# Scans from PSUM, the attention output projected ahead of its check, gates multiplied into centred values, and later residual sums in a three-layer perceiver kernel

## The chip, the cores and the metric

The kernel runs on one core of a Trainium2 chip (trn2). The metric is device time in microseconds, the median of several executions. One more execution is taken with a profiler; all durations of instructions come from that one.

The engines that matter are PE (TensorE, matrix products; PEld is its weight load), DVE (VectorE), ACT (ScalarE), POOL (GpSimd) and SP, which starts DMAs here. They run independently and wait for each other through semaphores. Products land in PSUM, which has 8 banks of 512 fp32 columns for each of 128 partitions; everything else lies in SBUF.

## The reference

The input `x` has 32 sequences of 64 tokens with 128 features, and `ctx` has 32 contexts of 1601 rows with 96 features. All is fp32. Three layers follow each other:

```python
x = x + xattn(layernorm(x), ctx)     # 16 heads of 8, softmax over 1601 keys, then @ Wo + bo
x = x + gla_block(layernorm(x))      # gated linear attention and a gated feed-forward layer
x = x + slot_ffn(layernorm(x))       # routing to 64 slots, slot update, slot attention, read-out

# gla_block(x), per head: a state S of 8x8, stepped along the 32 sequences' axis
xb = rmsnorm(x, scale1)
S = a_t[:, None] * S + k_t[:, None] * v_t[None, :];   o_t = q_t @ S
o = (o - mean(o)) / sqrt(var(o) + 1e-5)               # per head
x = x + (o * silu(xb @ wog.T + bog)) @ wo.T
x = x + (silu(n @ w_gate.T) * (n @ w_up.T)) @ w_down.T,   n = rmsnorm(x, scale2)
```

If the softmax of the cross attention gives a NaN anywhere, the whole attention is replaced by a uniform one.

## The kernel before

Everything after the attention works on arrays of 128 features by 2048 tokens (a "slot" of a large SBUF tile, the arena), in 4 chunks (c) of 512 tokens. Each engine has its own program, written out by hand with waits on counted semaphores, so the order of lines is the order of work on that engine.

**Attention** takes the first 581 us. Its last steps on DVE are in `dve_gather`: the reciprocal of the softmax sums (L535), three tests that the sums are in range, and then the product that writes the attention's output AT. `all_rows` then reduces the tests to a number; PE sums it over partitions (L914) and DVE casts it into `flag` (L659). Every engine loads the flag into a register and branches: if a sum was out of range, a slow general path runs (`g_pe`, `g_dve`). Otherwise DVE adds the value bias to AT (L1209), PE multiplies by Wo into banks 4 to 7 (the first `gemm`, L687), and DVE adds the output bias and the residual (L1213, into X).

**A norm** (`norm_pe`, `norm_act`, `norm_dve`) is: PE centres with a product (L253), DVE copies the result to SBUF (L284), ACT squares it, PE averages the squares (L232), ACT takes the root, DVE the reciprocal (L289), PE spreads that over the partitions (L245), DVE multiplies (L294). The RMS norms are the last five steps alone. After the root of the second one, DVE adds a constant (L342) and takes the reciprocal.

**The gated scan.** The state of 8x8 per head is worked off in 8 rounds (v) for the 8 value columns. PE computes v, the gate's hidden layer g1, keys gk, the gate's second layer g2 and queries gq, one product per chunk each. DVE splits v into three bf16 parts, SP stacks them with 12 DMAs, and ACT turns g2 into the decay (slot 7) with a sigmoid. Then for each round and chunk:

- PE spreads value column v over a head's rows (`pe_values_out`, L696), into PSUM bank c;
- DVE multiplies it by the keys (`dve_kv`, L715), from PSUM into SBUF;
- DVE runs the recurrence over the tokens (`dve_scan`, L722), from two SBUF inputs, decay and product, into one of two state buffers;
- POOL (chunks 0 to 2) or DVE (chunk 3) multiplies the state by the queries (`query_state`, L730);
- PE sums that over each head (`pe_head_sum`, L707), accumulating over the rounds in banks 4 to 7.

The output is then normed per head ("normo": into slot 6), multiplied by the output gates (L1247, slot 8) into slot 9, and projected by `gemm` with g_wo. DVE adds the residual (L1251, into slot 10); from it goes the second RMS norm and, on POOL, the sum with X (L861), which the feed-forward layer's last addition needs. POOL then clears a buffer for the third layer (L864).

`tensor_tensor_scan(out, a, b, 0.0, mult, add)` computes state = a * state + b along the free axis. In `gemm`, `ready` and `free` name semaphores that are waited for ahead of each chunk.

## Time and profile before

| | |
|---|---|
| median of 3 runs | 900.53 us (897.66 to 901.66) |
| profiled execution, its own time | 900.05 us |
| its span, first to last instruction | 898.3 us |
| mean granted TensorE clock | 0.966 of full |
| busy: PE, PEld | 805.9 us (90%), 549.1 us (61%) |
| busy: DVE, ACT, POOL | 508.0 us (57%), 494.8 us (55%), 79.9 us (9%) |

Busy shares are averages over stages with different limits. All times below count from the span's start. "L715" is line 715 of the kernel before. A note in brackets at the end of a timeline row is how long the engine had been idle before it and what released it; "issue" means that nothing the profile shows did. The timeline merges neighbouring instructions of one kind, and a matrix product of 512 fp32 columns is two instructions on PE.

### The profile page before, as it was taken

The numbers are of one execution on the slowest core, as the hardware profiler recorded it, in microseconds if no ns is written. First come the engines' busy times: TensorE is split into PE (matmuls) and PEld (weight loads), VectorE is DVE, ScalarE is ACT, GpSimd is POOL, SyncE is SP. The second block draws the span as 40 slices with busy tenths as digits, with TensorE's granted clock in tenths as the row PEclk, the third lists the DMA queues.
The fourth block names the chain that finished last, engine by engine and source line by source line (L and its number), as shares of the span: only waits on it lengthen the run. The fifth ranks groups of instructions, "written<-read, shape, count | busy, mean of one in ns | idle before, by whom it ended". The sixth has DMA issues, their size and how long they took to land.

```text
span 898.3 us, 35351 instructions
## 1 busy us (share of the span) xinstructions
PE 805.9 (90%) x15910; PEld 549.1 (61%) x15910; DVE 508.0 (57%) x832; ACT 494.8 (55%) x557; POOL 79.9 (9%) x70
## 2 busy tenths in 40 slices
PE   6799999999999999999999999779766779958977
PEld 2457577787677777677777778545212354447456
DVE  4765745645535645545644644255999663463573
ACT  1266677777777777777777777726100222332522
POOL 2000000000000000000000000000333220000000
PEclk9999999999999999999999999979888899988989
DMA  7374354544443544444454453004000000000001
GB/s 225 93 266 124 103 160 127 173 138 131 144 131 116 165 138 124 151 137 130 146 154 123 135 163 119 3 3 71 0 0 0 1 0 1 0 1 1 1 0 47
DMA packets 62047, 84.11 MB, mean 94 GB/s; under 512 B 6992, under 2 KB 57680, under 8 KB 61520
## 3 DMA queue, kind: packets, MB, share of 16 engines
q1 hardware_dynamic: 61904, 81.89, 29.6%
q8 instruction: 127, 2.08, 1.0%
q14 instruction: 16, 0.13, 0.1%
HBM read 26.78 MB, written 1.05 MB: 31 GB/s over the span
## 4 chain that ended last, share of the span: by engine, by line
PE 65%; DVE 15%; issue 5%; SPq 1%; ACT 1%; DMA 1%; POOL 0%; DVEq 0%; ACTq 0%
PE PS L450 15%; PE PS L372 10%; PE PS L486 9%; PE PS L362 9%; PE PS L687 4%; PE PS L245 3%; DVE arena L722 3%; DVE arena L715 2%; PE PS L232 2%; PE PS L253 2%; PE PS L962 2%; PE PS L956 2%; PE PS L958 2%; PE PS L423 1%; DVE k_parts L382 1%
## 5 line engine op out<-in xcount | busy, mean ns | idle before, releaser
L525 ACT ACTIVATE arena<-PS 128x1024 f32<-128x1024 f32 (+1 forms) x416 | 402.5, 1021 | 151.3 <-PE PS L486 151.0
L450 PE MATMUL PS<-arena 128*32 128x128 f32 x6656 | 228.3, 273 | 3.0 <-issue 2.9
L450 PEld LDWEIGHTS PS<-arena 128*32 128x32 f32 x6656 | 188.0, 110 | 46.4 <-issue 38.5
L413 DVE COPY arena<-PS 128x512 f32<-128x512 f32 (+1 forms) x128 | 74.0, 589 | 164.1 <-PE PS L372 164.1
L486 PE MATMUL PS<-arena 64*128 64x128 f16 (+1 forms) x3328 | 131.4, 218 | 3.7 <-ACT arena L525 2.0
L486 PEld LDWEIGHTS PS<-arena 64*128 64x128 f16 (+1 forms) x3328 | 94.1, 95 | 47.3 <-issue 25.0
L362 PE MATMUL PS<-arena,WA 96*32 96x512 f32 (+1 forms) x1024 | 108.3, 520 | 10.6 <-DMA arena<-ctx_t 8.2
L372 PE MATMUL PS<-WA,arena 96*32 96x128 f32 (+1 forms) x3264 | 114.3, 276 | 2.9 <-issue 0.7
L372 PEld LDWEIGHTS PS<-WA,arena 96*32 96x32 f32 (+1 forms) x3264 | 83.9, 109 | 16.4 <-DVE k_parts L384 5.0
L430 POOL TENSOR_TENSOR arena<-arena,WA 128x512 f16<-128x512 f32 x32 | 33.3, 1041 | 513.9 <-PE PS L450 484.8
L382 DVE TENSOR_SCALAR arena<-PS,WA 128x512 f16<-128x512 f32 x64 | 40.5, 633 | 40.8 <-PE PS L362 40.7
L382 DVE TENSOR_SCALAR k_parts<-PS,WA 128x512 f16<-128x512 f32 x64 | 40.5, 633 | 32.5 <-PE PS L362 32.5
L722 DVE TENSOR_TENSOR_SCAN arena<-arena 128x512 f32<-128x512 f32 x32 | 55.1, 1723 | 0.0
L362 PEld LDWEIGHTS PS<-arena,WA 96*32 96x32 f32 x1024 | 23.8, 109 | 45.8 <-issue 19.3
L687 PE MATMUL PS<-arena,WB 128*128 128x512 f32 x96 | 43.0, 596 | 2.0 <-DVE arena L1247 1.4
L1104 ACT COPY arena<-PS 128x512 f32<-128x512 f32 x4 | 2.3, 586 | 73.3 <-PE PS L707 73.3
L384 DVE SCALAR_TENSOR_TENSOR arena<-PS,WA,arena 128x512 f16<-128x512 f32 x64 | 40.7, 636 | 2.3
L384 DVE SCALAR_TENSOR_TENSOR k_parts<-PS,WA,k_parts 128x512 f16<-128x512 f32 x64 | 40.7, 636 | 2.3
L245 PE MATMUL PS<-stat,back 128*128 128x128 f32 x224 | 28.2, 288 | 10.0 <-DVE stat L289 4.6
L245 PEld LDWEIGHTS PS<-stat,back 128*128 128x128 f32 x224 | 27.1, 202 | 11.4 <-DVE stat L289 5.5
L687 PEld LDWEIGHTS PS<-arena,WB 128*128 128x128 f32 x96 | 17.7, 190 | 23.3 <-issue 17.7
L696 PEld LDWEIGHTS PS<-arena,spread 96*128 96x128 bf16 x32 | 3.2, 99 | 47.0 <-DVE arena L715 45.5
(186 smaller groups left out, 739.2 us busy)
## 6 DMA issues: line engine op xcount, KB each, us to landing
arena<-ctx_t SPq DMA_DIRECT2D x32, 600.4 KB, 5.1
arena<-arena SPq DMA_DIRECT2D x140, 128.0 KB, 2.3
arena<-k_parts SPq DMA_DIRECT2D x128, 128.0 KB, 3.4
arena<-arena SPq DMA_DIRECT2D x64, 144.2 KB, 2.1
arena<-k_parts SPq DMA_DIRECT2D x64, 144.2 KB, 2.6
WB<-w_b SPq DMA_DIRECT2D x1, 3402.5 KB, 14.2
X<-x_t SPq DMA_DIRECT2D x1, 1024.0 KB, 9.1
X<-x_q SPq DMA_DIRECT2D x1, 1024.0 KB, 6.9
```

Source lines behind the costliest of these rows:

```text
L245: mm = PE.matmul(ps[:, bank, k * n:(k + 1) * n], matrix[:, at:at + P], stats[:, 0:n], start=True, stop=True)
L362: mm = PE.matmul(ps[cols, bank, 0:n], w("x_wk")[:, cols], ctx_sb[u][:, k0:k0 + n], start=True, stop=True)
L372: mm = PE.matmul(ps[m:m + rows, bank, o:o + P], ctx_sb[u][:, k0 + m:k0 + m + rows], w("x_wv"), start=True, stop=True)
L382: V.tensor_scalar(hi, ps[:, bank, 0:n], bias("x_bk"), None, ALU.add).then_inc(s["k_high"], 1)
L384: V.scalar_tensor_tensor(lo, ps[:, bank, 0:n], bias("x_bk"), hi, ALU.add, ALU.subtract)\
L413: return V.tensor_copy(v_sb[u][0:rows, 4 * g:4 * g + n, :, 0:16], ps[0:rows, bank, 0:n * P].rearrange("p (n h m) -> p n h m", n=n, h=PAIRS))
L430: return G.tensor_tensor(q_bd[u], q_stack[:, :, bass.ds(b * NQ, NQ)].unsqueeze(2).broadcast_to([P, 4, 2, NQ]), w("row_mask").unsqueeze(1). ...
L450: mm = PE.matmul(ps[32 * c:32 * c + 32, 4 + u, r * P:(r + 1) * P], v_sb[u][0:rows, i, h, :], p_sb[buf][0:rows, h * P:(h + 1) * P], start=( ...
L486: mm = PE.matmul(ps[0:rows, 2 * par + half, g * P:(g + 1) * P], k_stack[u][part, g, k0:k0 + rows], q_bd[u][part, g, :, :].rearrange("p e q ...
L525: A.activation(p_sb[P_RING[NB * u + i]][0:rows, :].rearrange("p (a n) -> p a n", a=2), ps[0:rows, 2 * par:2 * par + 2, :], ACT.Exp, scale= ...
L687: PE.matmul(ps[0:rows, banks + c, :], weight, chunk(src, c), start=True, stop=True)\
L722: V.tensor_tensor_scan(chunk(states[v % 2], c), chunk(slot(7), c), chunk(slot(9 + v % 2), c), 0.0, ALU.mult, ALU.add).then_inc(s["scan"], 1)
```

## The change

- `dve_kv` writes its product in place into PSUM bank c, and `dve_scan` reads it from there. `pe_values_out` for the next round now waits for the scan of that bank. All query products go to POOL (`pool_query`). The head sums are issued one chunk behind the values products.
- Ahead of the loop, PE's order is v, g1, g2, then per chunk the key product and the first values product, then queries, then per chunk the output gates' product and round 1's values product. The key copies move from ACT to DVE, between the first steps of the scan. The 12 DMAs count on one semaphore for each chunk. Two tiny ACT instructions call for the tables of Silu and Sigmoid earlier.
- The attention output is written ahead of the three tests. PE multiplies it by Wo (into banks 0 to 3) ahead of the flag's product. The value bias goes through Wo by itself as one column (`xo_bias`), and DVE's pass that added it to AT is gone. The general path repeats the projection.
- In the head norm, DVE multiplies the centred values by the gates while it would wait for the root (`gate_centred`); the norm's last product then writes the gated output into slot 9.
- POOL's residual sums wait for the end of the second RMS norm.

```diff
-            "normo": (slot(6), slot(6), slot(7), slot(11), "head_"),
+            "normo": (slot(6), slot(9), slot(7), slot(11), "head_"),
...
-                V.tensor_tensor(chunk(dst, c), chunk(centred, c), ps[:, c, :], ALU.mult).then_inc(s["norm_ready"], 1)
+                if scaled is not None:
+                    dve.wait_ge(s["gated"], c + 1)
+                V.tensor_tensor(chunk(dst, c), chunk(centred if scaled is None else scaled, c), ps[:, c, :], ALU.mult)\
+                    .then_inc(s["norm_ready"], 1)
...
-                if u == 1:
-                    pe.wait_ge(s["fin_out"], j + 1)
+                if u == 1 and j:
+                    pe.wait_ge(s["sum_step"], 4 * j)
...
+                PE.matmul(ps[:, 1, 0:1], w("x_wo"), bias("x_bv"), start=True, stop=True).then_inc(s["xo_bias"], 1)
...
+            dve.wait_ge(s["sum_step"], 4 * j + 1)
+            V.tensor_tensor(by_time(AT[:, :])[:, bass.ds(2 * j, 2), :], num.rearrange("p (u q) -> p u q", u=2),
+                            recip.rearrange("p (u q) -> p u q", u=2), ALU.mult).then_inc(s["fin_out"], 1)
             V.tensor_scalar(okay_a, den, SUM_LOW, None, ALU.is_ge).then_inc(s["sum_step"], 1)
             dve.wait_ge(s["sum_step"], 4 * j + 2)
             V.scalar_tensor_tensor(okay_b, den, SUM_HIGH, okay_a, ALU.is_le, ALU.mult).then_inc(s["sum_step"], 1)
             dve.wait_ge(s["sum_step"], 4 * j + 3)
             V.tensor_tensor(okay, okay, okay_b, ALU.mult).then_inc(s["sum_step"], 1)
-            V.tensor_tensor(by_time(AT[:, :])[:, bass.ds(2 * j, 2), :], num.rearrange("p (u q) -> p u q", u=2),
-                            recip.rearrange("p (u q) -> p u q", u=2), ALU.mult).then_inc(s["fin_out"], 1)
...
+                dve.wait_ge(s["xo_bias"], 1)
+                V.tensor_tensor(xo_bias, ps[:, 1, 0:1], bias("x_bo"), ALU.add).then_inc(s["xo_bias"], 1)
...
+                pe.wait_ge(v_stacked[c], 16 * 3)
             else:
-                pe.wait_ge(s["kv"], gla_count(v - 1, c))
+                pe.wait_ge(s["scan"], gla_count(v - 1, c))
             PE.matmul(ps[:, c, :], spread[:, (v % 2) * P:(v % 2 + 1) * P], chunk(v_stack[v // 2], c),
                       start=True, stop=True).then_inc(s["vv_ps"], 1)
         def pe_head_sum(pe, v, c):
-            if c < QS_POOL:
-                pe.wait_ge(s["qs"], QS_POOL * v + c + 1)
-            else:
-                pe.wait_ge(s["qs_dve"], v + 1)
+            pe.wait_ge(s["qs"], gla_count(v, c))
...
+            if v == 0:
+                dve.wait_ge(s["gk"], c + 1)
+            V.tensor_tensor(ps[:, c, :], ps[:, c, :], chunk(slot(5), c), ALU.mult).then_inc(s["kv"], 1)
+        def dve_scan(dve, v, c):
+            dve.wait_ge(s["kv"], gla_count(v, c))
+            if v == 0:
+                dve.wait_ge(s["gla_step"], 3 + 3 * NC + c)
             if v >= 2:
-                dve.wait_ge(s["scan"], gla_count(v - 2, c))
-            V.tensor_tensor(chunk(slot(9 + v % 2), c), ps[:, c, :], chunk(slot(5), c), ALU.mult).then_inc(s["kv"], 1)
-        def dve_scan(dve, v, c):
-            dve.wait_ge(s["kv"], gla_count(v, c))
+                dve.wait_ge(s["qs"], gla_count(v - 2, c))
+            V.tensor_tensor_scan(chunk(states[v % 2], c), chunk(slot(7), c), ps[:, c, :], 0.0,
+                                 ALU.mult, ALU.add).then_inc(s["scan"], 1)
+        def pool_query(pool, v, c):
+            pool.wait_ge(s["scan"], gla_count(v, c))
             if v >= 2:
-                dve.wait_ge(*((s["qs"], QS_POOL * (v - 2) + c + 1) if c < QS_POOL else (s["qs_dve"], v - 1)))
-            V.tensor_tensor_scan(chunk(states[v % 2], c), chunk(slot(7), c), chunk(slot(9 + v % 2), c), 0.0,
-                                 ALU.mult, ALU.add).then_inc(s["scan"], 1)
-        def query_state(queue, engine, v, c, done):
-            queue.wait_ge(s["scan"], gla_count(v, c))
-            if v >= 2:
-                queue.wait_ge(s["osum_ps"], gla_count(v - 2, c))
-            engine.tensor_tensor(chunk(QS[v % 2], c), chunk(slot(4), c), chunk(states[v % 2], c), ALU.mult)\
-                .then_inc(s[done], 1)
+                pool.wait_ge(s["osum_ps"], gla_count(v - 2, c))
+            G.tensor_tensor(chunk(QS[v % 2], c), chunk(slot(4), c), chunk(states[v % 2], c), ALU.mult)\
+                .then_inc(s["qs"], 1)
...
-                    sp.dma_start(v_target(a, c), chunk(v_parts[a], c)).then_inc(s["v_stacked"], 16)
+                    sp.dma_start(v_target(a, c), chunk(v_parts[a], c)).then_inc(v_stacked[c], 16)
...
-            pool.wait_ge(s["gq"], NC)
             for v in range(D):
-                for c in range(QS_POOL):
-                    query_state(pool, G, v, c, "qs")
-            for c in range(NC):
-                pool.wait_ge(s["x2"], c + 1)
+                for c in range(NC):
+                    if v == 0:
+                        pool.wait_ge(s["gq"], c + 1)
+                    pool_query(pool, v, c)
+            for c in range(NC):
+                pool.wait_ge(s["rms_ready"], 2 * NC)
                 G.tensor_tensor(chunk(X, c), chunk(X, c), chunk(slot(10), c), ALU.add).then_inc(s["x12"], 1)
-            pool.wait_ge(s["qs"], QS_POOL * D)
-            pool.wait_ge(s["qs_dve"], D)
+            pool.wait_ge(s["qs"], NC * D)
...
             pe.wait_ge(s["wb_rest"], 16)
+            pe.wait_ge(s["fin_out"], HALF + 1)
+            gemm(pe, w("x_wo"), AT, 0, "xo_ps")
             pe.wait_ge(s["worst"], 1)
-            PE.matmul(ps[0:1, 5, 0:1], okay_min, w("ones")[:, 0:1], start=True, stop=True).then_inc(s["count_ps"], 1)
+            PE.matmul(ps[0:1, 7, 0:1], okay_min, w("ones")[:, 0:1], start=True, stop=True).then_inc(s["count_ps"], 1)
             pe.wait_ge(s["flag_ready"], 1)
             f = pe.value_load(flag[0:1, 0:1])
             with pe.If(f < P):
                 with pe.Fori(0, B) as b:
                     g_pe(pe, b)
                 pe.wait_ge(s["worst"], 2)
-                PE.matmul(ps[0:1, 5, 1:2], real_min, w("ones")[:, 0:1], start=True, stop=True)\
+                PE.matmul(ps[0:1, 7, 1:2], real_min, w("ones")[:, 0:1], start=True, stop=True)\
                     .then_inc(s["count_ps"], 1)
                 PE.matmul(ps[:, 4, 0:B], w("x_wv"), ctx_mean, start=True, stop=True).then_inc(s["count_ps"], 1)
-            gemm(pe, w("x_wo"), AT, 4, "xo_ps", ready="ao")
+                pe.wait_ge(s["g_at"], 1)
+                gemm(pe, w("x_wo"), AT, 0, "xo_ps")
             norm_pe(pe, "norm2", lambda c: pe.wait_ge(s["x1"], c + 1))
             rms1_pe(pe)
             gemm(pe, w("g_wv"), slot(3), 4, "v_ps", ready=lambda c: (s["rms_ready"], c + 1))
             gemm(pe, w("g_wg1"), slot(3), 0, "g1_ps")
-            gemm(pe, w("g_wk"), slot(3), 4, "gk_ps", ready=lambda c: (s["gla_step"], 3 + 3 * c))
             gemm(pe, w("g_wg2"), slot(2), 0, "g2_ps", ready="g1", free="g1")
+            for c in range(NC):
+                pe.wait_ge(s["gla_step"], 3 + 3 * c)
+                PE.matmul(ps[:, 4 + c, :], w("g_wk"), chunk(slot(3), c), start=True, stop=True)\
+                    .then_inc(s["gk_ps"], 1)
+                pe_values_out(pe, 0, c)
             gemm(pe, w("g_wq"), slot(3), 4, "gq_ps", free="gk")
-            pe.wait_ge(s["v_stacked"], 16 * V_COPIES)
-            for c in range(NC):
-                pe_values_out(pe, 0, c)
-            gemm(pe, w("g_wog"), slot(3), 4, "og_ps", free="gq")
-            for c in range(NC):
+            for c in range(NC):
+                pe.wait_ge(s["gq"], c + 1)
+                PE.matmul(ps[:, 4 + c, :], w("g_wog"), chunk(slot(3), c), start=True, stop=True)\
+                    .then_inc(s["og_ps"], 1)
                 pe_values_out(pe, 1, c)
-            for v in range(D):
-                for c in range(NC):
-                    pe_head_sum(pe, v, c)
-                    if v + 2 < D:
-                        pe_values_out(pe, v + 2, c)
+            for n in range(NC * D):
+                if NC <= n < NC * (D - 1):
+                    pe_values_out(pe, n // NC + 1, n % NC)
+                if n >= 1:
+                    pe_head_sum(pe, (n - 1) // NC, (n - 1) % NC)
+            pe_head_sum(pe, D - 1, NC - 1)
             norm_pe(pe, "normo", lambda c: pe.wait_ge(s["o"], c + 1))
-            gemm(pe, w("g_wo"), slot(9), 4, "wo_ps", ready="gated")
+            gemm(pe, w("g_wo"), slot(9), 4, "wo_ps", ready=lambda c: norm_ready("normo", c))
...
+            A.activation(roots[:, 8:9], eps[:, 0:1], ACT.Silu)
...
-            for c in range(NC):
-                act.wait_ge(s["gk_ps"], c + 1)
-                A.copy(chunk(slot(5), c), ps[:, 4 + c, :]).then_inc(s["gk"], 1)
             act.wait_ge(s["gla_step"], 1)
+            A.activation(roots[:, 7:8], eps[:, 0:1], ACT.Sigmoid)
...
-            for c in range(NC):
-                V.tensor_scalar(chunk(AT, c), chunk(AT, c), bias("x_bv"), None, ALU.add).then_inc(s["ao"], 1)
-            dve.wait_ge(s["x_again"], 16)
+                V.sem_inc(s["g_at"], 1)
+                dve.wait_ge(s["xo_ps"], 2 * NC)
+            dve.wait_ge(s["xo_bias"], 2)
+            dve.wait_ge(s["x_in"], 32)
             for c in range(NC):
                 dve.wait_ge(s["xo_ps"], c + 1)
-                V.scalar_tensor_tensor(chunk(X, c), ps[:, 4 + c, :], bias("x_bo"), chunk(X, c), ALU.add, ALU.add)\
+                V.scalar_tensor_tensor(chunk(X, c), ps[:, c, :], xo_bias, chunk(X, c), ALU.add, ALU.add)\
...
-            dve.wait_ge(s["decay"], NC)
-            dve.wait_ge(s["gk"], NC)
-            V.memset(slot(7).rearrange("p (q t) -> p q t", t=B)[:, :, 0:1], 0.0).then_inc(s["gla_step"], 1)
-            dve.wait_ge(s["gla_step"], 3 + 3 * NC)
+            def keys_out(c):
+                dve.wait_ge(s["gk_ps"], c + 1)
+                V.tensor_copy(chunk(slot(5), c), ps[:, 4 + c, :]).then_inc(s["gk"], 1)
+                dve.wait_ge(s["decay"], c + 1)
+                V.memset(chunk(slot(7), c).rearrange("p (q t) -> p q t", t=B)[:, :, 0:1], 0.0)\
+                    .then_inc(s["gla_step"], 1)
+            keys_out(0)
             dve_kv(dve, 0, 0)
+            keys_out(1)
             for n in range(NC * D):
                 if n + 1 < NC * D:
                     dve_kv(dve, (n + 1) // NC, (n + 1) % NC)
                 dve_scan(dve, n // NC, n % NC)
-                if n % NC == QS_POOL:
-                    if n < NC:
-                        dve.wait_ge(s["gq"], NC)
-                    query_state(dve, V, n // NC, QS_POOL, "qs_dve")
-            norm_dve(dve, "normo")
-            for c in range(NC):
+                if n + 2 < NC:
+                    keys_out(n + 2)
+            def gate_centred():
+                for c in range(NC):
+                    dve.wait_ge(s["norm_centred"], base("normo") + c + 1)
+                    V.tensor_tensor(chunk(slot(10), c), chunk(slot(7), c), chunk(slot(8), c), ALU.mult)\
+                        .then_inc(s["gated"], 1)
+            norm_dve(dve, "normo", ahead=gate_centred, scaled=slot(10))
+            for c in range(NC):
+                dve.wait_ge(s["wo_ps"], c + 1)
                 dve.wait_ge(*norm_ready("normo", c))
-                V.tensor_tensor(chunk(slot(9), c), chunk(slot(6), c), chunk(slot(8), c), ALU.mult)\
-                    .then_inc(s["gated"], 1)
-            for c in range(NC):
-                dve.wait_ge(s["wo_ps"], c + 1)
                 V.tensor_tensor(chunk(slot(10), c), chunk(slot(0), c), ps[:, 4 + c, :], ALU.add).then_inc(s["x2"], 1)
             rms2_dve(dve)
             for c in range(NC):
```

## Rows read from the trace of the kernel before

**Rows 1.** The page, part 4: shares by engine of the chain that ended last.

```profile
PE 65%; DVE 15%; issue 5%; SPq 1%; ACT 1%; DMA 1%; POOL 0%; DVEq 0%; ACTq 0%
```

**Rows 2.** Stretches: us; busy us (count) of PE, PEld, DVE, ACT, POOL; clock; DMA.

```profile
657.60:667.30 9.70, 7.85 (x12) 2.36 (x12) 9.67 (x11) 0.00 (x0) 3.81 (x3) 0.65 0.00 0
667.30:677.00 9.70, 5.00 (x12) 1.59 (x12) 9.67 (x10) 0.00 (x0) 3.80 (x3) 0.98 0.00 0
```

**Rows 3.** Timeline, scan loop: start us, us, engine, line, operation, tiles, count, idle before.

```profile
647.83 0.68 DVE L715 TENSOR_TENSOR arena<-PS,arena 128x512 f32<-128x512 f32 x1
648.43 1.21 DVE L722 TENSOR_TENSOR_SCAN arena<-arena 128x512 f32<-128x512 f32 x1
...
649.57 0.66 DVE L715 TENSOR_TENSOR arena<-PS,arena 128x512 f32<-128x512 f32 x1
649.73 1.26 POOL L730 TENSOR_TENSOR arena<-arena 128x512 f32<-128x512 f32 x1 [3.61 <-DVE arena L722]
650.15 1.92 DVE L722 TENSOR_TENSOR_SCAN arena<-arena 128x512 f32<-128x512 f32 x1
```

**Rows 4.** Source view, line 722: count, duration min/median/max in ns, first and last start.

```profile
L722 DVE TENSOR_TENSOR_SCAN arena<-arena x32: 1192/1918/2009, 628.8 to 703.1; 128x512 f32<-128x512 f32 x32
```

**Rows 5.** Groups by line, 626 to 738 us, DVE: count, busy us, mean ns.

```profile
L1251 DVE TENSOR_TENSOR arena<-arena,PS 128x512 f32<-128x512 f32 x4 | 2.6, 684 | 0.2 <-PE PS L687 0.2
L1247 DVE TENSOR_TENSOR arena<-arena 128x512 f32<-128x512 f32 x4 | 2.5, 685 | 0.0
```

**Rows 6.** Timeline, PE in one chunk of the scan loop near 660 us.

```profile
660.02 0.61 PE L696 MATMUL PS<-arena,spread 96*128 96x512 bf16 x1 [0.47 <-DVE arena L715]
...
660.42 1.91 PE L707 MATMUL PS<-arena,WB 128*128 128x512 f32 x2
```

**Rows 7.** Timeline, before the loop: PE's products, DVE's first work, the first scan.

```profile
609.96 17.33 PE L687 MATMUL PS<-arena,WB 128*128 128x512 f32 x40
...
625.20 0.11 DVE L1233 MEMSET arena<- 128x64 f32 x1 [6.32 <-ACT arena L1094]
...
628.82 1.21 DVE L722 TENSOR_TENSOR_SCAN arena<-arena 128x512 f32<-128x512 f32 x1
```

**Rows 8.** Timeline, end of the loop: scans, POOL's last product, first centring.

```profile
701.22 3.03 DVE L722 TENSOR_TENSOR_SCAN arena<-arena 128x512 f32<-128x512 f32 x2
...
703.22 2.10 POOL L730 TENSOR_TENSOR AT<-arena 128x512 f32<-128x512 f32 x1 [1.16 <-DVE arena L722]
...
707.19 3.60 PE L253 MATMUL PS<-arena,WB 128*128 128x512 f32 x8
```

**Rows 9.** Timeline, attention's end: reciprocal, flag, output projection, centring.

```profile
581.36 0.96 DVE L535 RECIPROCAL small<-PS 128x128 f32<-128x128 f32 x1 [1.20 <-PE PS L423]
...
584.16 0.14 DVE L659 CAST flag<-PS 1x1 int32<-1x1 f32 x1 [0.37 <-PE PS L914]
...
588.65 6.68 PE L687 MATMUL PS<-AT,WB 128*128 128x512 f32 x8 [4.52 <-issue]
...
595.16 3.60 PE L253 MATMUL PS<-X,WA 128*128 128x512 f32 x8
```

**Rows 10.** Timeline, head norm: the last scaling, the output product.

```profile
719.39 0.69 DVE L294 TENSOR_TENSOR arena<-arena,PS 128x512 f32<-128x512 f32 x1 [0.18 <-PE PS L245]
...
720.73 3.70 PE L687 MATMUL PS<-arena,WB 128*128 128x512 f32 x8 [1.38 <-DVE arena L1247]
```

**Rows 11.** Timeline, second RMS norm; and the same operations in other norms.

```profile
603.09 0.23 DVE L311 TENSOR_SCALAR stat<-stat 128x128 f32<-128x128 f32 x1
...
727.28 2.65 DVE L342 TENSOR_SCALAR stat<-stat 128x128 f32<-128x128 f32 x1 [2.13 <-ACT stat L338]
728.06 1.79 POOL L864 MEMSET arena<- 128x2048 f32 x1
...
730.98 5.47 PE L245 MATMUL PS<-stat,back 128*128 128x128 f32 x32 [4.04 <-DVE stat L344]
...
786.40 3.84 PE L245 MATMUL PS<-stat,back 128*128 128x128 f32 x32 [1.13 <-DVE stat L289]
```

21 lines of the change are left out of this document (11 added, 10 removed).

## Prediction

> **What bounds the kernel now.** I began with the chain of waits on the page: PE 65%, DVE 15%, issue 5% of the span [rows 1]. PE's part is the attention loop, which ends near 581 us; the change touches only a reordering there. So I cut the rest by time, read a table of stretches, and then the timeline of each stretch.
>
> Between 628 and 704 us lies the gated scan: 8 rounds (v) of 4 chunks (c). Read the table first: in a round of 9.70 us PE works 5.00 us at a granted clock of 0.98, or 7.85 us at 0.65 [rows 2]. PE is not full. The timeline shows who is: DVE's instructions touch end to end [rows 3]. Look at the scan's duration. It takes 1.21 us when POOL is idle (at 648.43) and 1.92 us when POOL's product started shortly before it (POOL from 649.73 to 651.00, scan from 650.15 to 652.07). The scan then ends 1.07 us after POOL does: it did almost nothing until POOL had finished. The product ahead of it (L715), which has one input in PSUM, runs beside the same POOL instruction in 0.66 us. So two engines exclude one another where DVE has two SBUF inputs. Of 32 scans the median is 1918 ns and the shortest 1192 [rows 4]: 24 of them pay about 0.71 us. The exclusion also works the other way: POOL's last product, begun at 703.22 under a scan, took 2.10 us [rows 8], against 1.26 in [rows 3].
>
> **The change, part by part.**
>
> *Scan loop.* L715 writes its product back into the PSUM bank, the scan takes it from there, so the scan has one SBUF input; all 32 query products go to POOL. DVE per chunk becomes one L715 and one uncontended scan. The price is a start-to-start distance: from 647.83 to 649.57 in [rows 3] is 1.74 us. A round is 4 x 1.74 = 6.96 us instead of about 9.7, the length of each stretch in [rows 2]. Two prices are not in the trace: a DVE output into PSUM, and a scan reading PSUM. For the input side the nearest rows are a two-input product with SBUF and PSUM, 684 ns, and one with SBUF alone, 685 ns [rows 5]: zero, within 0.03 us either way, as the 1.21 and 1.19 of the scans differ. For the output side no row is near; a pass over 512 elements is 1.21 - 0.66 = 0.55 us (scan less product), so the ends are one pass less its start-up, 0.66 - 0.55 = 0.11 us cheaper, and one pass more, 0.55 us dearer. I take zero, since the input side shows no difference, and keep the ends.
>
> The Trainium skill ("VectorE: DVE Perf Modes", section on the TRN2 errata) speaks against this edit: it gives a PSUM source 120 fixed cycles against 58 from SBUF, an estimate of 62 / 0.96 GHz = 65 ns more for a scan, 2 us over 32 scans. The rows of the two products do not show that difference; by the page the sum would be 2 us higher.
>
> Beside DVE, POOL needs 1.27 us plus about 0.15 to start, below 1.74. PE needs 5.00 / 4 = 1.25 us a chunk at the high clock. The values product (L696) for the next round now waits for the scan of its bank, not for L715; it is issued right behind scan n and needed by L715 of chunk n+4, which starts two scans and two products later, 3.5 us; L696 and its hand-over need some 0.6.
>
> *Loop start.* Before, DVE was idle for 6.32 us up to 625.20, so its value split ended at 618.88; the first scan began at 628.82, behind 20 products of PE, 17.33 us in one run or 0.86 each [rows 7]. Now the key product and the first values product of a chunk come straight after g2, and the query product after them. Product by product: v and g1 609.96 to 616.8, g2 to 620.3, first key product 621.1, key copy on DVE (moved from ACT; about 0.7, as L1251 [rows 5]) to 622.0, L715, next key copy, first scan at about 624.1 instead of 628.8. The gates are there: sigmoid needs g2's first chunk (617.7) and ACT, whose two table loads are now called for ahead of their users, gets there near 619.3 by my estimate; values product and key product follow at 620.3, so a microsecond is to spare. The cost comes back in round 0: two more key copies lie between the scans, and the third waits in DVE's queue behind the second scan, so PE's fourth query product waits for it until 628.7, with output gates and L696 of round 1 queued behind. Round 0 ends at 632.75 by my list; then 28 chunks x 1.74 = 48.7, the last scan ends at 681.5. Before, the last two scans ended at 701.22 + 3.03 = 704.25 [rows 8]. Gain 22.8 us.
>
> *Loop end.* From the last scan's end to the first centring product it was 707.19 - 704.25 = 2.94 us, with POOL and DVE in each other's way. Now POOL 0.08 + 1.26, hand-over 0.1, head sum 1.0 (two passes of 0.45 and start-up): 2.45. Gain 0.5.
>
> *Attention's end.* The output projection goes ahead of the check. Before: reciprocal at 581.36, check flag at 584.16 + 0.14, and PE issues its projection only at 588.65, 4.35 us after the flag, at the low clock (6.68 us for 8 passes, where 8 centring passes take 3.60) [rows 9]. The row puts PE's wait down to issue, so I read it as PE's own way past the branch. After: AT is complete near 582.75 (0.96 reciprocal, 0.4 product), PE has paused only 1.5 us, so I take the high clock: projection to 586.3, count product behind it, flag near 586.75 (later by 2.45, and everyone waits for it), PE past the branch at 591.1. The four x1 additions of DVE (0.7 each) are done by then. But PE has again been idle over 4 us, and as the clock was low for about 6 us after such a pause, the centring takes 6.5 instead of 3.5: it ends near 597.6 against 598.76. Gain 1.1. If the clock stays up, 4.1; if the projection itself runs low, a loss of 2.1. The bias product in front of it costs nothing while PE waits for the last accumulator copy; uncovered, under 0.9 (a 512-column product, 3.60 / 4). The bias additions removed (L1209) were hidden by PE's branch delay.
>
> *Head norm.* Before, the wo product began after all four scalings and the first gate product, 720.73, though the first scaling was ready much earlier [rows 10]. Now the gates are multiplied in DVE's wait for the root, where four products of about 0.62 (2.5 in all [rows 5]) just fit (0.1 late by my count), and wo follows PE's spreading at 719.36. Gain 1.37 - 0.1 = 1.3.
>
> *Residual sums later.* L342 took 2.65 us while POOL worked, and the same operation 0.23 elsewhere (L311); it ends with POOL's memset, 729.85 [rows 11]. With POOL moved behind the norm that is 2.4 us. PE's pause of 4.04 us becomes 1.6, so its 32 products should cost 3.84, as those at 786.40 behind a short pause, not 5.47: another 1.6. Gain 4.0. The sums now lie beside the first feed-forward chunk; its DVE products have a PSUM input, and the first consumer stands behind 12 products of PE (10 us at 0.86), against 4 sums of about 1.26.
>
> Sum: 22.8 + 0.5 + 1.1 + 1.3 + 4.0 = 29.7. The profiled execution lasted 900.05, so 870.4; the median lies 0.5 higher, so **871**.
>
> **Rivals.**
> 1. *PE's clock paces the scan.* At the low level a chunk is 0.40 + 1.91 = 2.31 us of PE from 660.02 to 662.33 [rows 6], over 1.74. DVE has 3.5 - 0.6 = 2.9 us of lead and loses 0.57 a chunk, so a few low microseconds hide; if it stays low throughout, 28 x 0.57 = 16: 887. For it: rounds at 0.65 stand in the table. Against: PE's share of a round rises from about half to 5.00 / 6.96 = 72%.
> 2. *The lock stays*, because a scan takes the shared way whatever its input (the change doing not what it says). Each of 28 chunks costs 0.71 more: 20 back, 890. Against: L715 and L1251 run at 0.66 and 0.68 beside POOL. The Trainium skill ("SBUF — State Buffer", Who interferes with whom) ties the lock to two SBUF inputs; nothing here shows a scan.
> 3. *Reading and writing one PSUM bank takes turns*: L715 needs one pass more, 32 x 0.55 = 17.6: 888.
> 4. *Slower:* the same place, but two more passes, 32 x 1.10 = 35: 906. It decides from 29.7 / 32 = 0.93 us per product on, 1.7 passes. Nothing in the trace speaks for it except that no DVE output goes into PSUM there.
>
> **How the numbers follow.** Forecast 0.67 (its own range 866 to 875: full clock at attention's end, the 0.11 per product on the low side, a few waits in round 1 on the high side). Rival 1: 0.14, spread from 872 to 887. Rival 2: 0.08. Rival 3: 0.08. Rival 4: 0.03. The range 866 to 887 holds the first two, about 8 in 10. A measurement of this kernel can tell about 0.5% (4.5 us) from no change. Slower by more: 0.02, most of rival 4; within: 0.02, its rest and a milder form of it; faster: 0.96.
>
> **What would show it.** Scans near 1.2 us with POOL beside them, and L715 near 0.66: the loop step. A scan of 1.9: rival 2. An L715 of 1.2: rival 3. DVE idle ahead of L715 with PE as releaser at a low clock: rival 1. First scan near 43 us after attention's last gather (581.3 to 624), L342's successor at 0.23, wo directly behind the spreading. The forecast is wrong if a round isn't near 7 us.

## The result and the profile after

The changed kernel takes **870.81 us** (median, 868.75 to 873.19) beside 900.44 us for the kernel before; the ratio is 0.967, 95% interval 0.965 to 0.969. The forecast was 871. Measured again beside later experiments, the same kernel gave 0.962 (0.960 to 0.965) and 0.966 (0.963 to 0.969), so a difference under some 0.4% between two kernels is not settled by these medians. The profiled execution lasted 869.11 us, its span 867.3 at a mean granted clock of 0.984.

The page's chain of the changed kernel. PE has 77% of it, against 65% in [rows 1], but the shares of [rows 1] add up to only 88% of the span, so the two chains are not alike and the rise is not read as an effect of the change. POOL's 4% are the query products, which it now has to itself.

```profile
PE 77%; DVE 14%; POOL 4%; issue 4%; ACT 1%; DMA 1%; DVEq 0%; POOLq 0%; SPq 0%; ACTq 0%
```

Stretches of two rounds of its scan loop, columns as in [rows 2].

```profile
643.10:649.90 6.80, 5.00 (x12) 1.59 (x12) 6.80 (x9) 0.00 (x0) 5.09 (x4) 1.00 0.00 0
649.90:656.70 6.80, 5.00 (x12) 1.59 (x12) 6.80 (x9) 0.00 (x0) 5.08 (x4) 1.00 0.00 1
```

A round is 6.8 us instead of 9.7. DVE is busy throughout, as before, but with 4 products and 4 scans alone; POOL has 4 products instead of 3. PE still needs 5.00 us, and its granted clock is at the high level in both, where one of the two rounds of before had 0.65. Now the timeline of one chunk, to be laid beside [rows 3].

```profile
643.09 0.67 DVE L719 TENSOR_TENSOR PS<-PS,arena 128x512 f32<-128x512 f32 x1
...
643.25 1.27 POOL L736 TENSOR_TENSOR arena<-arena 128x512 f32<-128x512 f32 x1 [0.44 <-DVE arena L728]
...
643.67 1.21 DVE L728 TENSOR_TENSOR_SCAN arena<-arena,PS 128x512 f32<-128x512 f32 x1
644.79 0.67 DVE L719 TENSOR_TENSOR PS<-PS,arena 128x512 f32<-128x512 f32 x1
```

Look at the second and third row: POOL works from 643.25 to 644.52, the scan starts inside that time and takes 1.21 us. Before, it took 1.92 in that place. The source view says that of all 32 scans and of the 32 products into PSUM (count, then shortest, median and longest in ns), where [rows 4] had 1192, 1918 and 2009.

```profile
L728 DVE TENSOR_TENSOR_SCAN arena<-arena,PS x32: 1195/1209/1210, 622.8 to 677.3; 128x512 f32<-128x512 f32 x32
L719 DVE TENSOR_TENSOR PS<-PS,arena x32: 674/674/700, 620.8 to 675.5; 128x512 f32<-128x512 f32 x32
```

Start and end of the loop in the timeline, the answers to [rows 7] and [rows 8].

```profile
608.64 10.46 PE L693 MATMUL PS<-arena,WB 128*128 128x512 f32 x24
618.95 1.02 PE L945 MATMUL PS<-arena,WB 128*128 128x512 f32 x2
619.80 0.38 PE L703 MATMUL PS<-arena,spread 96*128 96x512 bf16 x1
...
620.00 0.69 DVE L1247 COPY arena<-PS 128x512 f32<-128x512 f32 x1 [2.44 <-PE PS L945]
...
622.80 1.21 DVE L728 TENSOR_TENSOR_SCAN arena<-arena,PS 128x512 f32<-128x512 f32 x1
...
627.15 1.12 PE L693 MATMUL PS<-arena,WB 128*128 128x512 f32 x2 [1.03 <-DVE arena L1247]
...
629.39 0.70 DVE L719 TENSOR_TENSOR PS<-PS,arena 128x512 f32<-128x512 f32 x1 [0.37 <-PE PS L703]
...
676.13 2.32 DVE L728 TENSOR_TENSOR_SCAN arena<-arena,PS 128x512 f32<-128x512 f32 x2
...
677.41 2.49 POOL L736 TENSOR_TENSOR AT<-arena 128x512 f32<-128x512 f32 x2 [0.44 <-DVE arena L728]
...
680.92 1.45 PE L253 MATMUL PS<-arena,WB 128*128 128x512 f32 x3
```

The first scan starts 14.16 us after v's first product (608.64), against 18.86 before. The price of the moved key copies is there as well: PE waits 1.03 us for the last of them, and DVE 0.37 us for a values product of round 1. The last two scans need 2.32 instead of 3.03 us, and centring follows 2.47 us behind the last scan (676.13 + 2.32).

Attention's end, head norm and second RMS norm in the timeline, the answers to [rows 9 to 11].

```profile
581.58 0.96 DVE L539 RECIPROCAL small<-PS 128x128 f32<-128x128 f32 x1 [1.14 <-PE PS L426]
...
583.09 3.67 PE L693 MATMUL PS<-AT,WB 128*128 128x512 f32 x8 [1.58 <-DVE AT L541]
...
586.92 0.15 DVE L665 CAST flag<-PS 1x1 int32<-1x1 f32 x1 [2.88 <-PE PS L922]
...
591.56 5.88 PE L253 MATMUL PS<-X,WA 128*128 128x512 f32 x8 [4.68 <-DVE X L1228]
...
685.16 2.49 DVE L1264 TENSOR_TENSOR arena<-arena 128x512 f32<-128x512 f32 x4
...
689.37 3.72 PE L245 MATMUL PS<-stat,WB 128*128 128x256 f32 x16 [2.35 <-DVE stat L289]
...
692.92 3.60 PE L693 MATMUL PS<-arena,WB 128*128 128x512 f32 x8
...
699.37 0.23 DVE L345 TENSOR_SCALAR stat<-stat 128x128 f32<-128x128 f32 x1 [2.12 <-ACT stat L341]
...
700.64 3.84 PE L245 MATMUL PS<-stat,back 128*128 128x128 f32 x32 [1.61 <-DVE stat L347]
...
705.34 1.27 POOL L868 TENSOR_TENSOR X<-X,arena 128x512 f32<-128x512 f32 x1 [25.44 <-DVE arena L350]
```

The projection runs at the high clock (3.67 us) ahead of the flag; PE then stands idle for 4.7 us again, and what pays the low clock is now the centring, 5.88 instead of 3.60. In the head norm Wo's product starts where PE's spreading ends. In the RMS norm the 2.65 us have become 0.23, PE's pause 1.61 and its spreading 3.84; POOL's sums start at 705.34, behind the norm.

### The profile page after: what moved, and what is told of

Same layout as the page of the kernel before. It is cut to its first block, busy times and chain, and to the rows that moved or that the text cites. A ratio compares the mean times of both kernels' runs of the same rounds, so it can differ in the third digit from the quotient of the medians.

```text
span 867.3 us, 35362 instructions
## 1 busy us (share of the span) xinstructions
PE 792.7 (91%) x15912; PEld 545.6 (63%) x15912; DVE 484.7 (56%) x828; ACT 493.0 (57%) x555; POOL 89.3 (10%) x78
## 3 DMA queue, kind: packets, MB, share of 16 engines
q8 instruction: 127, 2.08, 1.1%
HBM read 26.78 MB, written 1.05 MB: 32 GB/s over the span
## 4 chain that ended last, share of the span: by engine, by line
PE 77%; DVE 14%; POOL 4%; issue 4%; ACT 1%; DMA 1%; DVEq 0%; POOLq 0%; SPq 0%; ACTq 0%
PE PS L453 18%; PE PS L375 12%; PE PS L365 11%; PE PS L489 11%; PE PS L245 3%; PE PS L693 3%; PE PS L253 2%; POOL AT L736 2%; POOL arena L736 2%; PE PS L426 2%; PE PS L232 2%; PE PS L976 2%; PE PS L970 2%; PE PS L972 2%; PE PS L403 1%
## 5 line engine op out<-in xcount | busy, mean ns | idle before, releaser
L728 DVE TENSOR_TENSOR_SCAN arena<-arena,PS 128x512 f32<-128x512 f32 x32 | 38.6, 1209 | 0.0
L693 PE MATMUL PS<-arena,WB 128*128 128x512 f32 x80 | 36.3, 597 | 1.6 <-DVE arena L1247 1.0
L736 POOL TENSOR_TENSOR arena<-arena 128x512 f32<-128x512 f32 x16 | 20.3, 1271 | 78.3 <-ACT arena L1111 70.6
L1124 ACT ACTIVATE arena<-PS 128x512 f32<-128x512 f32 x16 | 9.6, 598 | 31.8 <-PE PS L970 31.8
```

What stands on the lines that cost most here:

```text
L693: PE.matmul(ps[0:rows, banks + c, :], weight, chunk(src, c), start=True, stop=True)\
L728: V.tensor_tensor_scan(chunk(states[v % 2], c), chunk(slot(7), c), ps[:, c, :], 0.0, ALU.mult, ALU.add).then_inc(s["scan"], 1)
L736: G.tensor_tensor(chunk(QS[v % 2], c), chunk(slot(4), c), chunk(states[v % 2], c), ALU.mult)\
```

## The experiments

One table serves all of them. Each column is a stretch between two landmarks of the profiled execution, in us: A from the attention's reciprocal to that of the second norm, B from there to the first scan, C to the end of the last scan, D to the second RMS norm's reciprocal, E to the end of the span. The ratio is to the kernel before, by medians, with its 95% interval.

| kernel | A | B | C | D | E | ratio |
|---|---|---|---|---|---|---|
| before | 20.34 | 27.12 | 75.43 | 25.72 | 168.33 | 1 |
| changed | 18.81 | 22.41 | 55.65 | 21.18 | 167.67 | 0.967 (0.965 to 0.969) |
| changed, `after_again` | 17.89 | 22.41 | 55.65 | 21.18 | 166.32 | 0.962 (0.960 to 0.965) |
| changed, `after_third` | 19.81 | 22.41 | 55.65 | 21.18 | 166.65 | 0.966 (0.963 to 0.969) |
| `e1_scan_from_sbuf` | 19.67 | 25.59 | 75.79 | 23.19 | 168.03 | 0.991 (0.988 to 0.994) |
| `e2_only_psum` | 18.69 | 27.12 | 58.86 | 26.58 | 168.62 | 0.979 (0.976 to 0.982) |
| `e3_sums_early` | 19.76 | 22.41 | 55.65 | 23.11 | 170.31 | 0.966 (0.964 to 0.969) |
| `e4_project_after` | 19.37 | 22.42 | 55.64 | 21.18 | 167.66 | 0.968 (0.965 to 0.970) |
| `e5_gates_after` | 18.20 | 22.42 | 55.64 | 22.83 | 167.27 | 0.967 (0.964 to 0.970) |
| `e6_busy_over_branch` | 16.62 | 22.41 | 55.65 | 22.86 | 168.25 | 0.963 (0.960 to 0.966) |
| `e7_one_query_on_dve` | 17.90 | 22.42 | 60.94 | 22.48 | 168.18 | 0.973 (0.969 to 0.977) |
| `e8_order_before` | 18.06 | 27.05 | 53.57 | 21.19 | 167.73 | 0.964 (0.961 to 0.967) |
| `e9_busy_twice` | 16.16 | 22.42 | 55.64 | 22.87 | 165.60 | 0.960 (0.958 to 0.963) |
| `e10_busy_three` | 16.28 | 22.41 | 55.65 | 23.04 | 165.62 | 0.964 (0.961 to 0.966) |

B and C repeat to 0.01 us where the code is the same. A and E don't: the changed kernel alone spans 1.9 us in A. D repeats to 0.01 us in the changed kernel's three profiles, but it is 1.7 us longer in `e6` and `e9`, which leave the code of D alone: there the head norm's spreading took 5.4 us instead of 3.72. A step is therefore read from its own column, only B to D carry steps of 1 to 2 us, and D only where that spreading took 3.72 us, as it did in `e1`, `e3` and `e5`.

**Is it PSUM that frees the scan?** The theory is that two SBUF inputs exclude POOL; the rival, that POOL slows a scan whatever its inputs, and the gain came from elsewhere. In the first kernel everything else of the change stays; DVE also waits for all of v's stacking DMAs, which keeps the two new buffers free in time.

```diff
-  V.tensor_tensor(ps[:, c, :], ps[:, c, :], chunk(slot(5), c), ALU.mult)
+  V.tensor_tensor(chunk(slot(9 + v % 2), c), ps[:, c, :], chunk(slot(5), c), ALU.mult)
...
-  V.tensor_tensor_scan(chunk(states[v % 2], c), chunk(slot(7), c), ps[:, c, :], 0.0, ...)
+  V.tensor_tensor_scan(chunk(states[v % 2], c), chunk(slot(7), c), chunk(slot(9 + v % 2), c), 0.0, ...)
```

> The changed kernel with one part undone: the product goes to SBUF again and the scan has two SBUF inputs; all 32 queries stay on POOL. Theory (a scan with two SBUF inputs and POOL's query exclude one another, and the PSUM input is what removes that): scans back near 1.92 us wherever POOL runs, a chunk 2.42 instead of 1.71, so 28 x 0.71 = 20 us back, about 891. Rival (the loop's gain came from the queries' move to POOL and from the new order of PE, the lock is incidental): scans stay near 1.2 and the time within 2 us of 871.

The source view of its scans, a chunk of its timeline, and its first key copy:

```profile
L730 DVE TENSOR_TENSOR_SCAN arena<-arena x32: 1192/1920/1990, 624.6 to 699.2; 128x512 f32<-128x512 f32 x32
```
```profile
660.54 1.26 POOL L738 TENSOR_TENSOR AT<-arena 128x512 f32<-128x512 f32 x1 [1.16 <-DVE arena L730]
...
660.97 1.92 DVE L730 TENSOR_TENSOR_SCAN arena<-arena 128x512 f32<-128x512 f32 x1
```
```profile
621.80 0.69 DVE L1249 COPY arena<-PS 128x512 f32<-128x512 f32 x1 [5.62 <-DMA arena<-arena]
```

The 1.92 us are back beside the same POOL product, and the loop (C) is 20.14 us longer, 0.72 for each of 28 chunks. B grew by 3.2 us, all of it the added DMA wait, a price of the experiment: DVE's first key copy, which a DMA released, starts 4.24 us after PE's first key product (617.56) instead of 1.05. D grew by 2.0, all of it between the last scan and the centring (4.48 instead of 2.47): POOL's last product ends 0.8 us later, held up by the last scan again, and PE's last two head sums took 3.54 us at a granted clock of 0.53, instead of 2.35 at 1.00. The medians give back three quarters of the gain. The theory holds and the rival falls.

The converse: the kernel before, with nothing but the product and the scan in PSUM; chunk 3's query stays on DVE.

```diff
-  V.tensor_tensor(chunk(slot(9 + v % 2), c), ps[:, c, :], chunk(slot(5), c), ALU.mult)
+  V.tensor_tensor(ps[:, c, :], ps[:, c, :], chunk(slot(5), c), ALU.mult)
...
-  ... chunk(slot(9 + v % 2), c), 0.0, ...      # scan's second input
+  ... ps[:, c, :], 0.0, ...
...
-  pe.wait_ge(s["kv"], gla_count(v - 1, c))
+  pe.wait_ge(s["scan"], gla_count(v - 1, c))
```

> The kernel before with one part alone: the product is written back into PSUM, the scan reads it there, and the values product waits for the scan. Chunk 3's query stays on DVE, everything else is as before. Theory: the 24 scans that met POOL fall from 1.92 to 1.21, so 24 x 0.71 = 17 us less than before, about 883; a round near 7.5 us (4 x 1.71 and one query of 0.6 to 0.7). Rival (it pays only together with the queries' move, or the longer hold on the PSUM bank makes PE late): within 3 us of 900, DVE idle ahead of its products with PE as releaser.

Its scans in the source view:

```profile
L720 DVE TENSOR_TENSOR_SCAN arena<-arena,PS x32: 1194/1209/1210, 625.5 to 683.2; 128x512 f32<-128x512 f32 x32
```

The scans are short, and C falls by 16.6 us with B unchanged, as the theory had it (17 us). This edit alone brings a ratio of 0.979, about two thirds of the gain.

**What is moving chunk 3's query worth?** The changed kernel with that one product back on DVE:

```diff
-  for c in range(NC):   pool_query(pool, v, c)
+  for c in range(3):    pool_query(pool, v, c)
...
+  # DVE, behind the scan of chunk 3
+  V.tensor_tensor(chunk(QS[v % 2], 3), chunk(slot(4), 3), chunk(states[v % 2], 3), ALU.mult)
```

> The changed kernel with the query product of chunk 3 back on DVE, behind its scan; POOL does chunks 0 to 2, and the stacking DMAs count on two semaphores for two chunks each. Theory (DVE sets the pace of the loop, so every instruction put back on it counts in full): one product of 0.6 to 0.7 us a round, 8 rounds, 5 us more, 876. Rival (DVE has slack, the pace is PE's or POOL's): within 1 us of the changed kernel.

A piece of DVE's timeline:

```profile
650.61 1.21 DVE L728 TENSOR_TENSOR_SCAN arena<-arena,PS 128x512 f32<-128x512 f32 x1
651.85 0.69 DVE L1266 TENSOR_TENSOR AT<-arena 128x512 f32<-128x512 f32 x1
652.46 0.69 DVE L719 TENSOR_TENSOR PS<-PS,arena 128x512 f32<-128x512 f32 x1
```

C is 5.29 us longer. From scan to the next product it is 1.85 us (650.61 to 652.46) instead of 1.13. A product of DVE costs what it takes, since DVE sets the loop's pace. The whole profile is 8.9 us longer than that of `after_again` on the same chip: D adds 1.3 us, with the spreading at 5.38, and E 1.9, which this step doesn't explain.

**Does the new order ahead of the loop pay?** PE's old order (all keys, then gates, queries, first values) and all four key copies ahead of the first product:

```diff
+  gemm(pe, w("g_wk"), slot(3), 4, "gk_ps", ...)
   gemm(pe, w("g_wg2"), slot(2), 0, "g2_ps", ...)
-  for c in range(NC):   key product c;  pe_values_out(pe, 0, c)
   gemm(pe, w("g_wq"), slot(3), 4, "gq_ps", free="gk")
+  for c in range(NC):   pe_values_out(pe, 0, c)
```

> The changed kernel with PE's old order ahead of the scan: keys, g2, queries and only then the first values products; all four key copies ahead of DVE's first product. The loop itself is unchanged. Theory (the start of the loop was bound by PE's queue): first scan about 4.7 us later, but the key copies no longer stand between the first scans, which gives back about 2 x 0.8 us and the wait for PE in round 1: 2.5 to 4.7 us more, 873.5 to 875.5. Rival (what is gained at the start is lost again in round 0, where DVE's key copies and PE's late query product lie): within 1 us of 871.

The first scan comes 4.64 us later (27.05), and the loop is 2.08 us shorter, as no key copies stand in round 0: by the trace the new order is worth 2.6 us. The expected 873.5 to 875.5 us did not come: the median was 869.08, and its ratio of 0.964 lies among the three of the changed kernel, so the medians can't show the step. This run also bounds two parts that were not undone singly, the earlier table calls and the DMAs counted by chunk: both are still in it, DVE stands idle for 2.81 us between the key copies and its first product, and B is only 0.07 us below the kernel before. Without the new order they bring nothing.

**The residual sums**, started as soon as their inputs are there, as before:

```diff
-  pool.wait_ge(s["rms_ready"], 2 * NC)
+  pool.wait_ge(s["x2"], c + 1)
```

> The changed kernel with one part undone: POOL's residual sums start as soon as their input is there, ahead of the second RMS norm's root. Theory (POOL holds DVE's addition, and the pause that PE then makes lowers its clock): DVE's addition 2.65 us instead of 0.23, PE's 32 spreading products 5.5 instead of 3.84, 4.0 us back, about 875. Rival (only the lock costs): the products stay at 3.84 and 2.4 us come back, about 873.

Its timeline in the second RMS norm:

```profile
695.88 4.96 POOL L868 TENSOR_TENSOR X<-X,arena 128x512 f32<-128x512 f32 x4 [14.85 <-DVE arena L1271]
700.50 2.16 DVE L345 TENSOR_SCALAR stat<-stat 128x128 f32<-128x128 f32 x1 [2.12 <-ACT stat L341]
700.78 1.79 POOL L870 MEMSET arena<- 128x2048 f32 x1
...
703.70 6.68 PE L245 MATMUL PS<-stat,back 128*128 128x128 f32 x32 [3.55 <-DVE stat L347]
```

DVE's small operation ends with POOL's memset again (702.66 and 702.57): 2.16 instead of 0.23 us, D up by 1.93. It has one SBUF input beside a constant, so two SBUF inputs are not the only case in which POOL holds DVE up. PE's pause is 3.55 instead of 1.61, and the spreading behind it is slow again, 6.68 instead of 3.84 (before: 5.47), within E; so the rival, by which only the 2.4 us of the held addition come back, falls. From Wo's product to the first gate product this profile is 4.8 us longer than the changed kernel's; the median, 871.25 where 875 was expected, shows no difference from it.

**The gates**, multiplied into the norm's output behind its scaling:

```diff
...
-  norm_dve(dve, "normo", ahead=gate_centred, scaled=slot(10))
+  norm_dve(dve, "normo")
+  for c in range(NC):
+      V.tensor_tensor(chunk(slot(9), c), chunk(slot(6), c), chunk(slot(8), c), ALU.mult)
```

> Undoes one part: the gates are multiplied into the head norm's output after its scaling, by four more products on DVE, and PE's output product waits for these; the rest as changed. Theory (of the four DVE products only those ahead of PE's first output product, and those by which DVE falls behind PE's four pairs, lie on the path): the loop's end to the second RMS norm's reciprocal becomes 22.5 to 23.0 us instead of 21.2, that is 1.3 to 1.8 us longer. Rival A (all four products on the path): 2.7 us longer. Rival B (PE's spreading hides them): under 0.5 us.

Timeline of the head norm's end:

```profile
690.18 2.49 DVE L1264 TENSOR_TENSOR arena<-arena 128x512 f32<-128x512 f32 x4
...
690.92 3.70 PE L693 MATMUL PS<-arena,WB 128*128 128x512 f32 x8 [1.38 <-DVE arena L1264]
...
692.58 1.90 DVE L1269 TENSOR_TENSOR arena<-arena,PS 128x512 f32<-128x512 f32 x3
```

PE waits 1.38 us, as in [rows 10], and D is 1.65 us longer with the spreading at 3.72 us in both: between the two rivals, where the theory put it. The medians don't show it.

**The projection**, put behind the branch again:

```diff
-  gemm(pe, w("x_wo"), AT, 0, "xo_ps")      # ahead of the flag's product
   PE.matmul(ps[0:1, 7, 0:1], okay_min, w("ones")[:, 0:1], ...)
   ...                                      # the branch on the flag
+  gemm(pe, w("x_wo"), AT, 0, "xo_ps")
```

> Undoes one part: the attention's output projection stands behind the branch on the check again, on both ways, everything else as changed. Theory (only the branch's few us of idle PE were filled, and the clock's fall follows PE's idle time there): reciprocal to the second norm's reciprocal becomes about 20.3 us, as before, instead of 17.9 to 18.8, so 1.5 to 2.4 us longer; the eight products run at the low clock, 6.7 instead of 3.7 us, and the centring behind them at the high one, 3.6 to 3.8. Rival A (the eight products' own 3.7 us lay wholly on the path): 3.7 us or more longer. Rival B (hidden, the flag's chain sets the end): under 0.5 us longer. In the median time about +2 us, near what the runs scatter by.

PE's timeline there:

```profile
583.34 0.19 PE L921 MATMUL PS<-WB,small 128*1 128x1 f32 x2 [2.67 <-DVE small L663]
587.91 5.82 PE L693 MATMUL PS<-AT,WB 128*128 128x512 f32 x8 [4.38 <-issue]
593.56 3.60 PE L253 MATMUL PS<-X,WA 128*128 128x512 f32 x8
```

The mechanism is as expected: the flag's product comes 2.61 us after the reciprocal (580.73) instead of 5.11, the low clock moves from the centring to the projection. The size is not: A is 19.37 where 20.3 was expected, only 0.6 above the changed kernel's first profile and below its third. The length of the slow part differs between executions (5.08 to 6.72 us for the same eight centring products, 5.09 and 6.68 for the projection of the unchanged code in `e2_only_psum` and in [rows 9]), so a gain of 1 to 2 us is neither shown nor excluded.

**Filling PE's pauses.** If the clock falls because PE is idle, products that nobody reads should keep it up. First five between the flag's product and the branch:

```diff
+  for c in range(5):
+      PE.matmul(ps[:, 5, :], w("x_wo"), chunk(AT, c % NC), start=True, stop=True)
   pe.wait_ge(s["flag_ready"], 1)
```

> The changed kernel with five more output projections (128x512, 0.86 us each) issued right behind the flag's product into an unused PSUM bank; nobody reads them. PE is then occupied over most of the 4.7 us in which it gets past the branch. Theory (the centring products run at the low clock because PE stood still before them, and PE's way past the branch doesn't need PE idle): the 8 centring passes take 3.6 us instead of 5.88, about 2.3 us less, 868.5. Rival (PE gets past the branch only when its queue is empty, or the clock falls all the same): 871 to 875.

PE's timeline of this kernel, and below it that of `after_again`, measured on the same chip:

```profile
590.98 3.70 PE L253 MATMUL PS<-X,WA 128*128 128x512 f32 x8 [0.18 <-issue]
...
686.61 5.40 PE L245 MATMUL PS<-stat,WB 128*128 128x256 f32 x16 [2.35 <-DVE stat L289]
```
```profile
589.40 5.40 PE L253 MATMUL PS<-X,WA 128*128 128x512 f32 x8 [4.25 <-DVE X L1228]
...
686.71 3.72 PE L245 MATMUL PS<-stat,WB 128*128 128x256 f32 x16 [2.36 <-DVE stat L289]
```

The centring is at the high clock, 3.70, and PE gets past the branch no later, so that rival falls. But 95 us on, in the head norm, behind the same pause of 2.35 us, the spreading takes 5.40 instead of 3.72, and D gives 1.68 of it back. The stretches show the lower clock (the column before the last two), first this kernel, then `after_again`; why it fell there is not shown:

```profile
687.90:691.70 3.80, 3.80 (x14) 3.15 (x14) 1.89 (x3) 0.00 (x0) 0.00 (x0) 0.72 0.00 0
```
```profile
688.00:691.80 3.80, 3.80 (x16) 2.75 (x15) 3.10 (x5) 0.00 (x0) 0.00 (x0) 1.00 0.00 0
```

The median, 866.43 us beside 865.35 for `after_again`, shows no gain.

Ten more such products ahead of the transposes of alpha, where PE stands for 10.4 us:

```diff
+  for c in range(10):
+      PE.matmul(ps[:, 3, :], w("x_wo"), chunk(slot(0), c % NC), start=True, stop=True)
   pe.wait_ge(s["alpha"], 2)
```

> As the kernel with five more projections, and ten more such products into an unused bank ahead of the transposes of the routing weights, where PE otherwise stands still for 10.4 us while DVE selects the top 8. Theory: these 16 transposes, 3.37 us in the changed kernel, take 1.9 as the 16 transposes ahead of the pause do (1.92): 1.5 us less than with the first five alone, about 867. Rival (the products end too early or the clock falls all the same): as with the first five alone.

The transposes of alpha in this kernel:

```profile
774.46 1.97 PE L1006 MATMUL PS<-WB,arena 128*128 128x128 f32 x16 [1.81 <-DVE arena L757]
```

They are quick, 1.97 us instead of 3.37 to 3.68 in the changed kernel, as expected (1.9). A is 1.7 us shorter than in `after_again`, D 1.7 us longer, E 0.7 us shorter. The median ratio, 0.960, is the lowest, but its interval overlaps that of `after_again` (0.960 to 0.965) beside it. Last, five more in the head norm's pause as well:

```diff
+  def busy_head():                          # between statistics and spreading
+      for c in range(5):
+          PE.matmul(ps[:, 5, :], w("x_wo"), chunk(slot(9), c % NC), start=True, stop=True)
```

> The changed kernel with work that nobody reads, put on PE in three pauses: five products ahead of the branch on the attention's check, ten ahead of the transposes of alpha (these two as tried together already, where the head norm's spreading then took 5.40 instead of 3.72 us at a granted clock of 0.58 to 0.96), and five more between the head norm's statistics and its spreading. The outputs are the same. Theory (the low clock follows PE's idle time, so a filled pause is followed by the high clock): the spreading 3.7 to 3.8 us again, the loop's end to the second RMS norm's reciprocal 21.2 us instead of 22.9; the whole about 1.7 us below the version with two filled pauses, 860 to 863 us, ratio 0.957 to 0.962. Rival (a low stretch that is filled away in one place turns up in another): the spreading is quick, but a later stage gives 1 to 2 us back, and the time is that of the changed kernel within 0.2%.

Its timeline there:

```profile
682.53 4.56 PE L964 MATMUL PS<-arena,WB 128*128 128x512 f32 x10
686.92 3.62 PE L245 MATMUL PS<-stat,WB 128*128 128x256 f32 x16
```

The spreading is quick again, 3.62 us. But I had sized the fill wrongly: an fp32 product is two rows of the timeline and 0.91 us, so five of them take 4.56 us, not 2.3, and the spreading starts 2.0 us after its input (the reciprocal, 1.75 us from 683.15). D doesn't gain, and the median is 866.34 where 860 to 863 was expected. None of the filled versions is shown to be faster than the changed kernel.

`after_again` and `after_third` are the changed kernel itself, the measure for these.

## Why the prediction held, step by step

The spans differ by 898.3 - 867.3 = 31.0 us, where the steps summed to 29.7. That the median met the forecast to 0.2 us is luck: the two later medians of the same kernel, 865.35 and 867.87, put the gain at 33.8 and 31.3 us, and the lower one lies just below the stated range of 866 to 887.

- **Loop start and rounds:** forecast 22.8, measured 24.5 (B and C together: 102.55 to 78.06). The first scan came at 622.80, 1.3 us ahead of the list, but v's first product had come 1.3 us earlier too (608.64 for 609.96): the start was forecast to the tenth. The two key copies cost what was said. The size that missed is the chunk's distance: 1.74 was read from before, 1.708 came (643.09 to 644.79 and on), 0.9 us over 28 chunks. Another 0.6 us: the last scan has its product behind it already and follows the one before directly (2.32 us for two), where the list had a full distance. Round 0 was 0.2 us shorter than listed.
- **PSUM as output and input:** taken at zero, bounded by -0.11 and +0.55. The product into PSUM takes 674 ns; the median of before was 662. The scan is 1209 ns, inside the 1.19 to 1.21 of the free scans of before. Rivals 3 and 4 (a pass or two more per product) fall with that. The 65 ns more for a PSUM source, worked out from the Trainium skill ("VectorE: DVE Perf Modes", TRN2 errata), don't show in these scans.
- **Rival 2, the lock stays:** it falls by the 32 scans of 1.20 to 1.21 us, nearly all beside a product of POOL, and, with the input put back, by 1.92. The Trainium skill ("SBUF — State Buffer", Who interferes with whom) names two SBUF inputs as the condition, and these two kernels agree for a scan.
- **Rival 1, PE's clock:** it falls. Every round of the loop shows the high level, 1.00; from the third round on PE is busy some 5.00 of 6.80 us.
- **Loop end:** forecast 0.5 with 2.45 us from scan to centring; measured 2.47.
- **Attention's end:** forecast 1.1, first measured 1.5. The steps came as listed (projection at the high clock, flag at 586.92, branch passed 4.6 us later, a slow centring), the slow part 5.88 instead of 6.5. The forecast's other case, 4.1 with the clock up, is near what the filled versions give: 3.7 to 4.2. But the changed code took 17.9 to 19.8 us here in eight profiles, and the code of before 20.34 and, in `e2_only_psum`, 18.69. Single pairs differ by anything from a loss of 1.1 to a gain of 2.5 us, so the step's own worth is not shown, and that 1.5 came near 1.1 is chance.
- **Head norm:** forecast 1.3; centring to Wo's product fell from 13.54 to 12.00, and undoing it costs 1.65. That the four products "just fit" was right: 2.49 us, ending as the root arrives.
- **Residual sums:** forecast 4.0, measured 4.2 (Wo's product to the first gate product, 15.55 to 11.39). Undoing the wait brings back 4.8: 1.9 ahead of the spreading and 2.9 in it.
- **Missed:** from the first gate product to the end the profiled execution was 1.0 us longer (162.0 to 163.0), for which the sum had no term. The code there is the same but for POOL's sums. The stretches show the granted clock at 0.74 in this profile, where the kernel before and the repeat of the changed kernel have 0.83 (in this order); the repeat took 161.6 us, so the loss belongs to the execution and not to the change:

```profile
819.60:839.60 20.00, 13.36 (x94) 13.17 (x93) 12.97 (x14) 4.48 (x7) 0.00 (x0) 0.74 0.00 0
```
```profile
851.80:871.80 20.00, 13.36 (x105) 13.05 (x104) 13.89 (x16) 4.48 (x7) 0.00 (x0) 0.83 0.00 1
```
```profile
817.00:837.00 20.00, 13.36 (x105) 12.94 (x104) 13.95 (x16) 4.48 (x7) 0.00 (x0) 0.83 0.00 1
```

So the total is closer than its terms: the loop gave 1.7 us more than forecast and the clock elsewhere took 1.0 back.

## What to carry to other kernels

Where an engine is busy end to end, look for one instruction with two durations and for what runs beside the long one; here moving one operand to PSUM removed the collision in all 32 scans, and one experiment with the operand put back showed it. The smaller gains (2.6, 1.7 and 4 to 5 us here) show in the trace and vanish in medians that scatter by 3 us, so read them from landmarks that repeat to 0.01 us, once you have looked whether PE's clock was the same between them. A pause that is filled is worth its local gain only: check the stages behind it, and size the fill by the trace's own time per product.

## What was not expected of the hardware

- The level of TensorE's clock behind a pause is not settled by that pause. Behind the same 2.35 us in the head norm the spreading took 3.72 us in the kernel before, in the changed kernel's three profiles and in `e1`, `e3`, `e4`, `e5` and `e8`, and 5.38 to 5.41 in `e2`, `e6`, `e7` and `e9`, whose earlier stages differ. There is one profile of each edit, so whether the edit or the execution decides stays open.
- Filling the 4.6 us of PE's way past the branch with products did not lengthen it: PE was past the branch 9.97 us after the reciprocal, against 9.55 to 10.14 in the changed kernel.
- A denser loop ran at a steadier clock: 1.00 in all rounds of 6.8 us, 0.65 and 0.98 in two of 9.7 us, with the same 5.00 us of PE work at the high level.
